# Attention in a transformer layer: two score buffers in turn across key pairs, and the value matmuls placed ahead of the score matmuls

**Trace summary.** How to read it: one execution, slowest core, us unless ns; L and a number is a source line. 1 busy time by engine, 2 the same in 40 slices (tenths; PEclk the granted TensorE clock), 3 DMA queues, 4 the chain that set the end, 5 groups by cost and what they waited for, 6 DMA issues and landing times.

```text
span 5734.4 us, 53403 instructions; the slowest of 8 cores (5710.7 to 5734.4 us)
## 1 busy us (share of the span) xinstructions
PE 4170.6 (73%) x15040; PEld 1525.7 (27%) x15040; DVE 1970.3 (34%) x3364; ACT 1607.2 (28%) x2501; POOL 182.2 (3%) x341
## 2 busy tenths in 40 slices
PE   3556666666699898888634766666767898889884
PEld 3321111111233343333223311111112343333332
DVE  1302232323232535535323032323222335254454
ACT  3312222222132323324133222222222323233230
POOL 0011111110000000000000000000000000000000
PEclk9975555555799999999855855555557999999997
DMA  1255444430233333343211200000002333333432
GB/s 53 43 101 96 85 88 84 91 68 0 90 131 141 142 128 131 134 158 133 96 55 30 43 2 0 0 0 0 0 9 94 147 121 147 147 133 121 160 141 74
DMA packets 97344, 490.23 MB, mean 85 GB/s; under 512 B 12000, under 2 KB 12032, under 8 KB 55088
## 3 DMA queue, kind: packets, MB, share of 16 engines
q1 hardware_dynamic: 59680, 385.93, 18.0%
q0 software_dynamic: 37392, 100.89, 9.8%
HBM read 486.81 MB, written 58.72 MB: 95 GB/s over the span
## 4 chain that ended last, share of the span: by engine, by line
PE 57%; DMA 13%; DVE 12%; ACT 10%; issue 6%; DVEq 0%; SPq 0%; ACTq 0%; POOL 0%; POOLq 0%
PE ps L937 24%; PE psS L662 9%; DMA w1r<-scrW 9%; DVE rrow L592 8%; PE ps L1001 8%; ACT etb L671 7%; PE psBC L596 4%; PE psOT L581 2%; PE psOT L625 2%; PE psC L468 2%; PE psA_r L328 2%; PE psA_tr L308 1%; PE psC L516 1%; DMA castslot<-w 1%; DMA rowsl<-rows 1%
## 5 line engine op out<-in xcount | busy, mean ns | idle before, releaser
L937 PE MATMUL ps<-xnT,w1r 128*128 128x512 bf16 x8192 | 1841.3, 384 | 250.7 <-DMA w1r<-scrW 199.7
L937 PEld LDWEIGHTS ps<-xnT,w1r 128*128 128x128 bf16 x8192 | 793.8, 99 | 1295.4 <-issue 401.8
L946 ACT ACTIVATE gbuf<-ps,b_sb 128x512 bf16<-128x512 f32 x1024 | 701.7, 687 | 1366.4 <-PE ps L937 1099.8
L671 ACT ACTIVATE etb<-psS 128x1024 bf16<-128x1024 f32 x512 | 524.2, 1024 | 1409.0 <-PE psS L662 1409.0
L592 DVE RECIPROCAL rrow<-psOT 1x512 f32<-1x512 f32 x128 | 429.0, 3352 | 1065.5 <-PE psOT L581 1065.5
L662 PE MATMUL psS<-qT,kT 64*128 64x512 bf16 x1024 | 506.2, 595 | 145.4 <-ACT etb L671 143.4
L596 PE MATMUL psBC<-rrow,ones_f 1*64 1x512 f32 x256 | 247.5, 1068 | 484.0 <-DVE rrow L592 484.0
L581 PE MATMUL psOT<-etb,v 128*65 128x512 bf16 x1024 | 535.1, 626 | 0.0
L1001 PE MATMUL ps<-wor,interT 128*128 128x512 bf16 x2048 | 443.8, 379 | 8.6 <-ACT gbuf L946 7.9
L955 DVE TENSOR_TENSOR sel<-gbuf,mbc 128x512 bf16<-128x512 bf16 x256 | 108.9, 426 | 842.1 <-ACT gbuf L946 841.9
L308 PE MATMUL psA_tr<-eye_f,arena 128*128 128x128 f32 x256 | 98.0, 443 | 328.2 <-DVE arena L293 292.4
(11 more groups left out here) (101 smaller groups left out, 2465.4 us busy)
## 6 DMA issues: line engine op xcount, KB each, us to landing
w1r<-scrW SPq DMA_DIRECT2D x256, 1024.0 KB, 7.7
wor<-scrWo SPq DMA_DIRECT2D x64, 1024.0 KB, 5.9
castslot<-w POOLq DMA_DIRECT2D x128, 256.0 KB, 5.0
scrW<-castslot POOLq DMA_DIRECT2D x128, 256.0 KB, 3.2
arena<-x SPq DMA_DIRECT2D x16, 1024.0 KB, 5.8
arena<-x SPq DMA_DIRECT2D x32, 512.0 KB, 5.6
out<-arena SPq DMA_DIRECT2D x32, 512.0 KB, 2.9
castslot<-wo POOLq DMA_DIRECT2D x32, 256.0 KB, 4.9
```

Of the source, the lines that this page charges most:

```text
L671: E.emit("scalar", lambda s, par_=par, pair_=pair, eo=eoff: s.activation(etb_t[:, eo + pair_ * 1024:eo + (pair_ + 1) * 1024], ps_s[par_][: ...
L937: t_.matmul(ps8[:, gp_ * 512:(gp_ + 1) * 512], w1r[:, sl_, cc_ * 512 + ic_ * 128:cc_ * 512 + (ic_ + 1) * 128], xnT[:, cc_, 8 + tb_ * 512:8 ...
L946: E.emit("scalar", lambda s, e_=e, icg_=icg, gp_=gpar: s.activation(gbuf[:, icg_ % 2, e_, :], ps8[:, gp_ * 512:(gp_ + 1) * 512], AF.Gelu, ...
```

**Starting point.**

- time, median of 2 runs (lowest, highest): 5853.8 us (5738.26, 5969.34)
- the profiled execution: its own time: 5736.02 us
- its span: 5734.4 us
- TensorE busy: 4170.6 us, 73%
- VectorE busy: 1970.3 us, 34%
- ScalarE busy: 1607.2 us, 28%
- score matmuls L662: 506.2 us busy, 145.4 us idle before them
- value matmuls L581: 535.1 us busy
- exponentials L671: 524.2 us busy, 1024 ns each
- reciprocals L592: 429.0 us busy, 3352 ns each
- broadcast matmuls L596: 247.5 us busy, 484.0 us idle before them

**Task.**

```python
xn = _layernorm(x, axis=-1)
# attention branch
q = xn @ q_w.T + q_b
xd = conv(xn, conv_w, stride 2) + conv_b      # 2048 tokens -> 1024 keys
k = xd @ k_w.T + k_b;  v = xd @ v_w.T + v_b
att = softmax(einsum('bhnd,bhmd->bhnm', q, k) * scale)
attn = einsum('bhnm,bhmd->bhnd', att, v) @ out_w.T + out_b
# feed-forward branch
h = gelu(einsum('th,ehi->tei', xn, W1) + b1)   # 4 experts, one chosen per token
ffn = _layer_norm(select(h) @ Wo + bo + xn, ln_gamma, ln_beta)
x = x + attn + ffn
```

**Patch.** The score buffer now alternates with every pair, counted across heads (`gp`), and a pair's score matmuls wait for the exponential of two pairs earlier. The value matmuls of a pair are emitted ahead of the score matmuls and the exponential instead of behind them. The arithmetic and the size of every instruction stay as they were.

```diff
+            npair = [0]
+            pair_exp = {}
             for qb in range(NQB):
                 for h in range(NH):
                     hp_, hh = h // 2, h % 2
-                    par = h % 2
-                    eoff = par * NKC * 512
+                    eoff = (h % 2) * NKC * 512
                     for pair in range(NKC // 2):
+                        if pend is not None:
+                            emit_ot_pair(pend, pair)
+                        gp = npair[0]
+                        npair[0] += 1
+                        spar = gp % 2
                         for j in range(2):
                             w = []
                             if j == 0:
-                                if pair > 0:
-                                    w.append((sSC, m_exp[((qb, h), pair - 1)]))
+                                if gp >= 2:
+                                    w.append((sSC, pair_exp[gp - 2]))
                                 else:
-                                    ph = prev_h(qb, h, 2)
-                                    if ph:
-                                        w.append((sSC, m_exp[(ph, NKC // 2 - 1)]))
-                                    else:
-                                        w.append((sSC, m_kqv_sc))
-                                        w.append((sV, m_v_done))
-                            E.emit("tensor", lambda t_, hp2=hp_, hh2=hh, p_=pair, qb_=qb, par_=par, j_=j:
+                                    w.append((sSC, m_kqv_sc))
+                                    w.append((sV, m_v_done))
+                            E.emit("tensor", lambda t_, hp2=hp_, hh2=hh, p_=pair, qb_=qb, par_=spar, j_=j:
...
-                        E.emit("scalar", lambda s, par_=par, pair_=pair, eo=eoff: s.activation(
+                        E.emit("scalar", lambda s, par_=spar, pair_=pair, eo=eoff: s.activation(
...
                         m_exp[((qb, h), pair)] = sSC.n
-                        if pend is not None:
-                            emit_ot_pair(pend, pair)
+                        pair_exp[gp] = sSC.n
```

**After the run.** The edit saved 5.2% of the run time.

The changed kernel takes 5443.7 us (median of 13 runs, lowest 5438.3) against 5740.1 us before (median of 10, lowest 5727.2). The ratio is 0.948, with a 95% interval of 0.946 to 0.951: 5.2% faster, about 296 us.

What follows compares the result with a forecast made beforehand. TensorE sets attention's pace, in a chain through ScalarE and VectorE. Removing waits saves 294 us (5444 us); with a higher clock, 183 plus 250 us gives 5305 us, eased to 5330 us, range 5240 to 5450 us.

Steps and rivals of the forecast that it cites:

- the two waits: In attention, TensorE's waits for the only score buffer and for the reciprocal shrink: 2.3 us a head, 294 us, to 5444 us.
- the clock: In attention, some 9 gapless us a head raise the granted 0.50 in most heads' second half; 433 us saved at most, 5305 us.
- The waits for the score buffer: In three pairs a head, the 0.33 us wait for the exponential reading the only score buffer goes: about 1.0 us a head.
- The scores under the reciprocal: At a head's end, the last score matmuls, 0.94 us, run under the 3.35 us reciprocal instead of ahead of it.
- The sum at the old clock: A head in attention falls from 14.65 to 12.35 us: 2.3 us, or 294 us over 128 heads, giving 5444 us.
- a hand-over and rounding: In each attention head, another 0.4 us goes with the pair's own hand-over and rounding.
- The argument from the output projection: Attention has gaps in every pair and a granted 0.50; the gapless output projection has 1.00, so closing gaps should raise the clock.
- The ceiling by the casts: In the first batch, weight casts end at about 1266 us, attention at 1449 us; the next stage awaits both: at most 183 us.

**Why the prediction was right about the two waits and wrong about the clock.**

**Main cause of the 296 us.** Two waits of TensorE went, at an unchanged clock: the one for the only score buffer, and part of the one for the reciprocal. With the score buffers alternating alone, a head fell from 14.65 to 13.54 us and the kernel's fastest run from 5727.2 to 5568.6 us; with the value matmuls ahead alone, to 13.31 us and 5553.6 us; with both, to 12.57 us and 5438.3 us. Between the first and the last broadcast of each sequence the changed kernel won 278.5 us. Of these, 118 ordinary stretches from one broadcast to the next won 250 us, 2.08 us each in most, and the six stretches with an output projection in them 28 us. They won more because the head behind a projection runs at a granted 1.00: from its first matmul to the next broadcast it took 11.0 to 12.2 us before and 7.6 us after, as four exponentials now follow each other at 1.09 us. Another 18 us lie outside these stretches, mostly ahead of the first broadcasts, and were not resolved.

**The time named and the time measured.** The prediction named 5330 us and allowed 5240 to 5450 us; measured were 5443.7 us, 114 us above the first and near the end of the second. That it lies inside is owed to a range that reached just past the 5444 us of the two waits alone, and not to the clock, which the named time was built on and which did not rise.

**The waits for the score buffer.** The prediction said that the 0.33 us waits in three of four pairs would go. Right: the idle time before the scores fell from 145.4 to 4.4 us, and the buffers alone won 1.11 us a head.

**The scores under the reciprocal.** It said that 0.94 us would slip under the 3.35 us reciprocal. Right: the idle time before the broadcast fell from 3.78 to 2.81 us. With the order alone it fell to 2.44 us, since a 0.33 us wait slipped under it as well.

**The sum at the old clock.** It gave 2.3 us a head: 1.0 us for the buffer waits, 0.94 us for the scores, and 0.4 us put down to a hand-over and rounding. The first two measured 0.99 and 0.97 us, and that last term was mis-sized: it came to 0.12 us. Without gaps a value block and a score block take 1.96 us together, not 1.88 us, and a head 12.57 us, not 12.35 us. (The terms given for 12.35 us add up to 12.3 us.) That the 5444 us which it named for this part agree with the measured 5443.7 us is luck: the 28 us that are missing in the heads were made up by the heads behind the projections and by the 18 us not resolved.

**The step that failed: the clock.** The prediction said that some 9 us without a gap in every head would raise the clock in the second half of most heads, and took 111 us more for it, down to 5330 us. TensorE indeed worked 9.76 us without a gap in each head, and the clock stayed at 0.50 (1.2 GHz). The idle time behind a head was not the cause: with the broadcasts moved two pairs later, TensorE was busy in 15 of 15 us and the clock was still 0.50. It was the kind of score matmul: with scores over 128 instead of 64 contraction rows, and no other instruction changed, the mean clock in attention was 0.77 and the kernel took 5273.7 us (5443.7 us without this), while widening the value matmuls from 65 to 128 output rows left 0.50 and 5439.7 us. The 128-row scores also closed pauses of about 0.1 us between blocks. These pauses alone do not explain the clock: in an output projection it rose after 2.3 us of idling and 2.3 us of 128-row matmuls, and score and value matmuls with such pauses ran 7.83 us at a stretch without a rise. No run took the pauses or the changed numbers of the scores apart from the rows. The argument from the output projection, which runs at 1.00, compared the gaps and not the shapes: its matmuls use 128 rows.

The Trainium skill (TensorE: Matmul & The Clock Gate, Part 1) says that a throttled clock is the default and that activity releases it, set by how busy the array has lately been. The trace agrees for an output projection before the change (on the slowest core): its matmuls began at 934.70 us, and the granted clock was 0.62 from 935 to 940 us and 1.00 from 940 to 945 us. For attention it differs if busy means the share of time with a matmul running, which was 100% at a granted 0.50; the measurement decides.

**The ceiling by the casts.** The prediction said that the first sequence can win at most 183 us, as the feed-forward phase behind it also waits for the weight casts. Right as a mechanism, but without effect here, since that sequence won only 148 us (1450.9 to 1303.3 us). It showed with the broadcasts moved two pairs later, where the feed-forward phase started 6.4 us behind the last cast, and against the changed kernel the first sequence won 41 us where the second won 174 us; and with 128-row scores, 27 us against 138 us.

**What to carry to other kernels.**

Where an engine alternates between a producer's and a consumer's work, put first what frees the longest chain behind it, and let a buffer alternate per step, not per group of steps. The gains are read from the idle time before each group, and they add up except for a wait that both parts remove. Before you count on a higher TensorE clock from closing gaps, look for a stretch of the same matmul shapes without gaps and read the granted clock there; here a stretch of other shapes, the output projection, misled. And where a second stream, here the casts at about 1260 us, ends soon behind the phase that you shorten, work out how much of the gain it leaves.

**What the runs showed of the hardware.**

- Matmuls over 64 contraction rows, in turn with full-height value matmuls, kept TensorE at a granted 0.50 through 15 us in which it was busy throughout (a broadcast of one row every 9.71 us included). The same order of matmuls with 128-row scores ran at a mean of 0.77 in spite of 3.35 us of idling in each head.
- A clock that is at 1.00 does not fall at once when such matmuls begin: behind the projection four pairs with 64-row scores ran at 1.00 (3.5 of 3.5 us busy), and it had fallen by the next head, behind 3.24 us of idling. With the broadcasts moved two pairs later, six such pairs ran at 1.00 (6.4 of 6.4 us busy from 3265.6 us), and it had fallen at 3275 us, behind 1.08 us of idling.
- The 64-row scores cost time at the low clock too. A block of two matmuls started 0.96 to 0.99 us after the one before it in the changed kernel, and 0.86 us with full scores, at the same 0.50. In the source view the idle time before the weight loads of the scores was 402.3 us with 64 rows and 178.7 us with 128. The Trainium skill (TensorE: Matmul & The Clock Gate, Part 1, on the array's architecture) says that weight loads can be pulled ahead of running matmuls. The timelines agree for the full scores, whose load began at 3337.64, 0.42 us ahead of their matmul at 3338.06; with 64 rows both began at 3369.51. That this makes the 0.1 us is an inference, not shown by a run of its own.
- Scores that are right and use 128 rows (for instance with zeros for the other head's half) were not tried, so it stays open whether they would raise the clock as the summed scores did.
